# Attention with a residual: an early tile's move and the next keys go ahead of half a residual, and VectorE takes two results later

## What was changed

In the opening of SyncE, tile 4's move and the load of batch 2's keys are issued ahead of the second half of batch 0's residual. Batch 2's bias, one load before, is split: the part for tile 8 goes first, with a semaphore of its own, and the rest behind the store of tile 0; GpSimd waits for each part at the tile that needs it. In the opening of VectorE, the result of tile 2 stands behind the low probabilities of tile 4, and the result of tile 4 behind the low queries and the maximum; one more step of VectorE is written out, with low queries ahead in the same manner.

```diff
--- before.py
+++ after.py
@@ -25,7 +25,7 @@
 
 FIRST_K = 1
 
-OPENING_ACT, OPENING_DVE, OPENING_POOL = 7, 8, 6
+OPENING_ACT, OPENING_DVE, OPENING_POOL = 7, 9, 6
 OPENING_SP = 10
 OPENING_PE = 5
 
@@ -102,6 +102,7 @@
     probe_ready = sem("probe_ready")
     stage_ready = sem("stage_ready")
     bias_loaded = [sem(f"bias_loaded{n}") for n in range(2)]
+    third_bias_loaded = sem("third_bias_loaded")
     first_k_loaded = [sem(f"first_k_loaded{n}") for n in range(C)]
     second_q_loaded = sem("second_q_loaded")
     sixth_tile_loaded = sem("sixth_tile_loaded")
@@ -293,15 +294,16 @@
             sp.wait_ge(exp_done, 4)
             move_probabilities(0, 3)
             load_values(0, 1)
-            sp.dma_start(x_sb[:, 0, C // 2:, :], x_p[0, :, C // 2:, :]).then_inc(second_x_loaded, 16)
-
-            sp.wait_ge(klo_done, C)
-            load_keys(0, 2)
             sp.wait_ge(pT_done, 1)
             sp.wait_ge(exp_done, 5)
             move_probabilities(0, 4)
+
+            sp.wait_ge(klo_done, C)
+            load_keys(0, 2)
+            sp.dma_start(x_sb[:, 0, C // 2:, :], x_p[0, :, C // 2:, :]).then_inc(second_x_loaded, 16)
             sp.wait_ge(q_ready, C - FIRST_Q)
-            load_bias(0, 2)
+            row = sp.value_load(stage_row[0:1, 2:3], min_val=0, max_val=2 * STAGES - 1)
+            sp.dma_start(bias[:, 0, 0, :], embed_rows[bass.ds(row, 1), :, :P]).then_inc(third_bias_loaded, 16)
             sp.wait_ge(qlo_done, C)
             sp.dma_start(q_sb[:, 0, 0, :, :], x_t[2, :, 0, :, :]).then_inc(third_q_loaded, 16)
             sp.wait_ge(out_done, 1)
@@ -309,6 +311,7 @@
             sp.wait_ge(exp_done, 6)
             move_probabilities(0, 5)
             store(0, 0)
+            sp.dma_start(bias[:, 0, 1:, :], embed_rows[bass.ds(row, 1), :, P:]).then_inc(bias_loaded[0], 16)
             sp.dma_start(q_sb[:, 0, 1:, :, :].rearrange("p j n s -> p j (n s)"), x_t_rows[2, :, 1:, :]
                          ).then_inc(q_loaded[0], 16)
             load_residual(0, 1)
@@ -379,9 +382,10 @@
                 elif opening(m, c, FIRST_BIAS + 1):
                     pool.wait_ge(q_loaded[1], 16)
                 elif opening(m, c, 2 * C) and j == 0:
-                    pool.wait_ge(bias_loaded[0], 32)
+                    pool.wait_ge(third_bias_loaded, 16)
                     pool.wait_ge(third_q_loaded, 16)
                 elif opening(m, c, 2 * C + 1) and j == 1:
+                    pool.wait_ge(bias_loaded[0], 32)
                     pool.wait_ge(q_loaded[0], 16)
                 elif j == 0:
                     wait(pool, bias_loaded[b % 2], m, 16, 16 * (b // 2 + 1))
@@ -677,13 +681,13 @@
             low_probabilities(0, 3)
             low_queries(0, 7)
             inverse(0, 4)
+            maximum(0, 6)
+            transpose_probabilities(0, 4)
+            low_keys(0, 8)
+            low_keys(0, 9)
+            low_probabilities(0, 4)
             result(0, 2)
-            maximum(0, 6)
-            low_keys(0, 8)
-            transpose_probabilities(0, 4)
-            low_keys(0, 9)
             inverse(0, 5)
-            low_probabilities(0, 4)
             result(0, 3)
             low_keys(0, 10)
             maximum(0, 7)
@@ -692,8 +696,14 @@
             low_queries(0, 8)
             inverse(0, 6)
             low_probabilities(0, 5)
+            low_queries(0, 9)
+            maximum(0, 8)
             result(0, 4)
-            low_queries(0, 9)
+            transpose_probabilities(0, 6)
+            low_probabilities(0, 6)
+            low_queries(0, 10)
+            inverse(0, 7)
+            result(0, 5)
             run_steps(dve, step, first=OPENING_DVE)
 
         @block.tensor
```

## The program it belongs to

```python
# x, f: (32, 512, 512) fp32; embed: (6, 512); stages: (32,)
bias = embed[stages][..., None]
q = x + bias
attn = softmax(einsum('bsd,btd->bst', q, f), axis=-1)
return x + einsum('bst,btd->bsd', attn, f)
```

## The kernel as it stood

| | |
|---|---|
| time, median of 3 runs | 710.9 us (710.79 to 711.02) |
| time of the profiled execution | 709.16 us |
| its span | 707.3 us |
| TensorE busy | 703.4 us (99%), 3097 matmuls |
| VectorE busy | 523.6 us (74%) |
| ScalarE busy | 370.5 us (52%) |
| GpSimd busy | 356.5 us (50%) |
| DMA on the one queue | 209.44 MB, 96.4% of 16 engines |

### Profiler output for the unedited kernel

One profiled execution on the slowest core, in us unless ns is written; L12 is line 12 of the kernel. 1 busy time (PEld: TensorE's weight loads), 2 busy tenths in 40 slices (PEclk: granted clock), 3 DMA queues, 4 the chain that ended last, 5 costly groups with the idle time before them and its releaser, 6 DMA issues.

```text
span 707.3 us, 11767 instructions
## 1 busy us (share of the span) xinstructions
PE 703.4 (99%) x3097; PEld 581.2 (82%) x3097; DVE 523.6 (74%) x908; ACT 370.5 (52%) x770; POOL 356.5 (50%) x262
## 2 busy tenths in 40 slices
PE   9999999999999999999999999999999999999998
PEld 6888888888888888888888888888888888888887
DVE  7887867787777777677776768777777767777765
ACT  6655555554555456544555555465545554455541
POOL 3654664445644546545466444564454654546630
PEclk9999999999999999999999999999999999999999
DMA  8899999999999999999999999999999999999944
GB/s 279 270 368 358 342 295 285 318 303 291 305 308 292 284 300 302 316 317 303 296 296 303 295 292 298 321 297 308 299 303 293 293 315 287 311 295 302 307 138 173
DMA packets 116679, 209.64 MB, mean 296 GB/s; under 512 B 12972, under 2 KB 78892, under 8 KB 100920
## 3 DMA queue, kind: packets, MB, share of 16 engines
q1 hardware_dynamic: 116640, 209.44, 96.4%
q10 hardware_dynamic: 24, 0.03, 0.0%
HBM read 142.30 MB, written 33.55 MB: 249 GB/s over the span
## 4 chain that ended last, share of the span: by engine, by line
PE 98%; DMA 1%; SPq 0%; ACT 0%; issue 0%; DVE 0%
PE ps_s L709 49%; PE ps_o L709 49%; DMA k_sb<-in_fside_first 1%; SPq L261 0%; SPq L264 0%; ACT k_hi L448 0%; DVE o_sb L604 0%
## 5 line engine op out<-in xcount | busy, mean ns | idle before, releaser
L398 POOL TENSOR_TENSOR v_lo<-v_sb,v_hi 128x512 fp32r<-128x512 f32 x128 | 170.4, 1351 | 316.8 <-ACT v_hi L458 316.8
L473 ACT ACTIVATE p_sb<-ps_s,negmax 128x512 f32<-128x512 f32 x128 | 88.1, 688 | 305.5 <-DVE negmax L573 305.5
L391 POOL TENSOR_TENSOR q_sb<-q_sb,bias 128x512 f32<-128x512 f32 x126 | 187.2, 1504 | 12.4 <-DVE q_lo L548 6.7
L573 DVE TENSOR_REDUCE negmax<-ps_s 128x1 f32<-128x512 f32 x128 | 87.9, 687 | 72.8 <-PE ps_s L709 72.6
L709 PE MATMUL ps_s<-k_hi,q_hi 128*128 128x512 f32 x512 | 138.0, 390 | 0.2 <-ACT k_hi L448 0.2
L709 PE MATMUL ps_s<-k_hi,q_lo 128*128 128x512 f32 x512 | 137.6, 389 | 0.0
L709 PE MATMUL ps_s<-k_lo,q_hi 128*128 128x512 f32 x512 | 137.3, 389 | 0.0
L709 PE MATMUL ps_o<-v_hi,pT_lo 128*128 128x512 f32 x512 | 136.7, 389 | 0.0
L709 PE MATMUL ps_o<-v_hi,pT_hi 128*128 128x512 f32 x512 | 136.7, 389 | 0.0
L709 PE MATMUL ps_o<-v_lo,pT_hi 128*128 128x512 f32 x512 | 136.5, 389 | 0.0
L548 DVE TENSOR_TENSOR q_lo<-q_sb,q_hi 128x512 fp32r<-128x512 f32 x128 | 102.0, 797 | 34.3 <-ACT q_hi L435 34.2
(11 more groups left out here) (41 smaller groups left out, 285.7 us busy)
## 6 DMA issues: line engine op xcount, KB each, us to landing
v_sb<-in_fside SPq DMA_DIRECT2D x32, 1024.0 KB, 9.0
pb_sb<-p_sb SPq DMA_DIRECT2D x512, 64.0 KB, 5.4
out<-o_sb SPq DMA_DIRECT2D x127, 256.0 KB, 8.8
k_sb<-in_fside_t SPq DMA_DIRECT2D x31, 1024.0 KB, 8.7
x_sb<-in_x SPq DMA_DIRECT2D x31, 1024.0 KB, 9.1
q_sb<-in_x_t SPq DMA_DIRECT2D x29, 1024.0 KB, 9.0
bias<-in_embed_rows SPq DMA_DIRECT2D x30, 256.0 KB, 7.9
q_sb<-in_x_first SPq DMA_DIRECT2D x4, 256.0 KB, 4.9
```

Source lines behind the costliest of these rows:

```text
L391: pool.tensor_tensor(tile, tile, rows, ALU.add).then_inc(q_ready, 1)
L398: pool.tensor_tensor(v_lo[:, half, n, :], v_sb[:, half, n, :], v_hi[:, half, n, :].bitcast(F32), ALU.subtract).then_inc(vlo_done, 1)
L473: act.activation(p_sb[:, c % 4, :], ps_s[c % 4][:, :], ACT.Exp, bias=negmax[:, c % 4:c % 4 + 1], accum_out=rowsum[:, c % 4:c % 4 + 1]).the ...
L573: dve.reduce_max(negmax[:, c % 4:c % 4 + 1], ps_s[c % 4][:, :], axis=AX.X, negate=True).then_inc(max_done, 1)
```

## Expected

The prediction took TensorE, busy without idle time from 30 to 40 us, to bound the kernel. It added 0.1 us at tile 4's bank and 0.2 us at tile 8's low queries to 710.9, giving 711.2 us, range 710.2 to 712.3.

## Measured

New time over old: 1.0037, so close to no change.

| | before | after |
|---|---|---|
| time, median of 7 runs | 710.79 us (710.47 to 711.25) | 713.88 us (712.06 to 714.81) |
| time of the profiled execution | 709.16 us | 713.88 us |
| its span | 707.3 us | 712.1 us |
| TensorE busy | 703.4 us | 705.9 us |

The ratio is 1.0037, with a 95% interval of 1.0026 to 1.0049: the change makes the kernel 2.6 us slower by the ratio, 3.1 us by the medians.

The account below looks back on a forecast made before the run.

Parts of the forecast that it names:

- the sum, 710.9 + 0.1 + 0.2: Whole kernel: 710.9 us plus 0.1 at tile 4's bank and 0.2 at tile 8's q_lo, giving 711.2 us.
- the bank of tile 4's values: TensorE's tile 4 values reuse tile 2's bank: wait 0.57 us with keys unmoved, nothing or 0.1 us with keys earlier.
- tile 8's low queries: Tile 8's q_lo may cost TensorE another 0.1 to 0.3 us, a wait of the same kind as at the bank.
- only a new wait of TensorE can show: TensorE, busy 10.00 of 10 us from 30 to 40 us, cannot gain from any engine's earlier start.
- The keys of batch 2: SyncE's load: issued at about 29.4 instead of 27.39 us, landing some 0.7 us earlier, about 35.4 instead of 36.11.
- The way to slower: Keys' 2.0 us later issue carries through to landing; tile 2's result ends about 42.4 us, TensorE stands 2.1 us: 713.0 us.

## Review

### Why the prediction was wrong

It forecast 711.2 us, 710.2 to 712.3, and gave 0.81 to no change beyond 0.2%; measured were 713.88 us, 0.37% more than before (0.26% to 0.49%).

**The main cause.** The change puts tile 2's result behind tile 4's transpose, two low keys and the low probabilities on VectorE, and it is taken at 40.35 us instead of 34.50 us. SyncE waits for three results ahead of tile 6's move, so it stands idle until 41.16 us, 3.1 us past the issue before; batch 2's values and batch 3's keys are issued 3.4 and 2.4 us late, on DMA engines with a busy share of 1.01 to 1.08 from 40 to 70 us; the keys, which also took 11.1 instead of 8.8 us from issue to landing (why is open), are there at 59.4 instead of 54.7 us; and TensorE waits 1.84 us for tile 7's low probabilities, which stand behind those keys' low parts on VectorE. With SyncE's wait for the third result put behind that move and that load, and all else as changed, the kernel took 710.39 us (ratio to before 0.9994, 0.9979 to 1.0010) although the result still came at 40.18 us; the same edit on the kernel before won nothing (1.0000, 0.9988 to 1.0013).

**The step that failed** is the sum, 710.9 + 0.1 + 0.2: it has two new waits of TensorE, for the bank of tile 4's values and for tile 8's low queries, and no term for what else the late result holds up. That "only a new wait of TensorE can show" held; but of the late result the prediction asked only what TensorE itself waits for, the bank. It had VectorE's new order right and placed the result at 40.10 to 40.84 us (measured 40.35 to 41.08), but did not look for the others that wait for a result. SyncE does, and it issues nothing behind its wait. This term was missing altogether: 2.13 us at tile 7's low probabilities in the profiled execution, and 1.60 us of half clock behind them; in a second execution, at full clock in this stretch, 0.73 us there and 1.60 us at tile 12's low keys. With SyncE's wait put later neither was there. The wait is in SyncE's code a few lines below the lines changed. The Trainium skill, "DMA: Bandwidth & Descriptors", "Anatomy of one DMA — SWDGE (gpsimd) path", says that a DMA's wait for a semaphore takes place on the issuing sequencer before dispatch; the trace agrees, with nothing issued from 38.80 to 41.16 us, though ScalarE had the probabilities to be moved ready at 37.9 us.

**The bank of tile 4's values** was put at 0.1 us. It took 0.53 us by the starts of the matmul groups, 0.23 us of it shown as idle: close to the 0.57 us that the prediction had for keys landing no earlier, but partly by chance. TensorE was itself 0.48 us behind, which takes that much off the wait; and VectorE came later than thought, as the two low keys, now one behind the other beside GpSimd's work, took 3.07 us where they had taken 0.69 and 1.16 with a transpose between them, so tile 4's low probabilities started at 39.75 instead of 39.49 us.

**The keys of batch 2** were expected to be issued at about 29.4 us and to land 0.7 us earlier, at 35.4. They were issued at 30.67 us, as the move ahead of them took 3.56 us to issue instead of 2.51, and ScalarE's high parts of them started at 36.09 instead of 36.11 us, in an execution whose TensorE ran 0.48 us behind; so they came about 0.5 us earlier only against TensorE.

**The way to slower** that was named, keys landing 1.5 us later because they are issued 2.0 us later, did not happen: they were issued 3.3 us later and landed in 5.4 us instead of 8.7. The time of 713.0 us that it gave is near the measured one by luck: the loss came by another mechanism.

**Tile 8's low queries**, 0.1 to 0.3 us in the prediction, cost nothing in the changed kernel's first trace, and 0.67 us where SyncE's wait was put later.

**A first theory made from the result missed as well**: that tile 2's result back in its old place would win all back. With it alone put back the kernel took 713.78 us, since the residual's second half, issued behind the keys, lands at 37.9 instead of 33.3 us, and the result waits 4.45 us for it at the head of VectorE's queue. TensorE then loses its time at tile 4's values and tile 8's scores, ahead of 50 us. With the loads' part of the change alone it was 712.27 us, with VectorE's part alone 712.59 us. Each part makes this one result late on its own: at 37.34 and at 41.39 us instead of 34.50. How much of the loss is half clock can't be told from the medians; of ten further executions of the changed kernel eight had a mean clock of 1.0 and took 711.67 to 714.19 us, so most of it is not.

### What to carry to other kernels

When an operation is put later on one engine, list every wait on its semaphore, those of the engine that issues the DMAs first: a wait there delays all loads behind it, and the bill can come late, here 20 us after, at an operation that never waited for the one moved. Where such a wait guards only a store, put it directly ahead of the store. And where the busiest engine has no idle time, as TensorE here, a reordering of the engines around it has nothing to win there and only waits to add. To find a loss of a few microseconds, compare the starts of the same matmul groups in both traces: the idle times alone (0.23 and 1.84 us) showed less than half of the 4.3 us.

### What the runs showed of the hardware

- **Half clock after one wait, but not after every one.** TensorE waited 1.84 us and worked again from 61.42 us. It was granted 1.00 until 62.5 us, 0.60 in the half microsecond behind, and 0.50, that is 1.2 of 2.4 GHz, from 63 to 66 us; then 0.98 and 1.00. A group of four matmuls took up to 1.71 us (64.01 to 65.72) instead of 0.91. After waits of 1.85 and 1.79 us at 42 us, in the kernel with VectorE's part of the change alone and in the one with tile 2's result put back, the clock stayed at 1.00 from 40 to 52 us; yet other executions of the same two kernels, of 714.92 and 715.28 us, had a mean clock of 0.995. The Trainium skill, "TensorE: Matmul & The Clock Gate", Part 1, has these two states for the clock gate; the 0.50 and 1.00 of the rows agree.
- **The landing of a load need not follow its issue.** In the eight traces of this case batch 2's keys were issued between 26.9 and 31.0 us and landed between 35.8 and 37.7 us (the start of their high parts, for which ScalarE stood idle), and the earliest issue (26.92) had one of the latest landings (37.41). For batch 3's keys the changed kernel's landing moved by more than its issue, 4.7 against 2.4 us.
- **VectorE slowed beside GpSimd, or GpSimd beside VectorE.** In the changed kernel two k_lo took 3.07 us together from 36.76 us, while GpSimd subtracted values (33.61 to 39.28 us), and one took 0.67 us at 41.73 us, when GpSimd was idle. In the kernel before a k_lo at 36.78 us took only 0.69 us, but the subtraction that GpSimd began at 36.88 us took 1.75 us, where another took 1.30. The Trainium skill, "SBUF — State Buffer", "Who interferes with whom", says that a VectorE instruction with two SBUF inputs contends with a GpSimd instruction that reads SBUF. These rows agree; no run here took GpSimd's work away to show it.
